# A second bank for turned probabilities, spare rooms for two inputs, and 14 products a tick in an attention and feed-forward kernel

## What was changed

- In FIRST, the probabilities of odd heads are turned into `score_ps`, those of even heads into `pt_ps`; a transpose waits for the low part of the head two before, and no longer for that of the head before. The last head of FIRST is turned and multiplied a tick sooner. `keep_busy` writes `turn_ps`, waits until that is read, and leaves out each fourth tick.
- In SECOND, the x of batch 2 is loaded at tick 4 into `y_in` and a part of `h_full`, that of batch 3 at tick 10 into the room of `p_parts`; both are normalised into `x_in`, at ticks 9 and 25 in place of 11 and 27. Their statistics are taken sooner too.
- `MM_TICK` of SECOND is 14 in place of 15; the last tick takes what is left of the 480 products. The turns of its last y tiles and its sums move behind.
- The second and third parts of the values are made a part of a tick to two parts later in all steps, and at the start ScalarE splits q and k ahead of the first piece of weights.

```diff
 FILLS = H_PAIR // 4
-LAG_T_FIRST, LAG_T, LAG_V = 2, 1, 3
+LAG_T, LAG_V = 1, 3
 PT, PT_LATER = 3, 4
 TICKS = H_PAIR + 6
-MM_TICK = {4: 15, 2: 15}
+MM_TICK = {4: 15, 2: 14}
 OVERLAP = 4
...
 VALUES_1 = {(4, 1): (0, 1), (13, 1): (1, 0), (18, 1): (1, 1), (28, 1): (2, 0)}
-VALUES_2 = {(t + 1, 2): which for (t, _), which in VALUES_1.items()}
-VALUES_3 = {(t + 2, 0): which for (t, _), which in VALUES_1.items()}
+VALUES_2 = {(t + 2, 1): which for (t, _), which in VALUES_1.items()}
+VALUES_3 = {(t + 2, 2): which for (t, _), which in VALUES_1.items()}
...
             {(36, 2): 0, (37, 0): 1, (37, 1): 2, (37, 2): 3})
-TAIL_SECOND = TAIL._replace(norm={(30, 1): 0, (32, 1): 1, (35, 1): 2, (35, 2): 3},
-                            turned={(31, 0): 0, (33, 0): 1, (35, 1): 2, (35, 2): 3},
-                            split={(31, 2): 0, (33, 2): 1, (36, 0): 2, (36, 1): 3})
-SUMS_SECOND = (36, 2)
-TAIL_FIRST = Tail({(34, 1): 1}, {(34, 2): 2, (35, 0): 3}, {(35, 0): 2, (35, 1): 3}, {(35, 0): 2, (35, 1): 3})
+TAIL_SECOND = TAIL._replace(norm={(30, 1): 0, (32, 1): 1, (35, 0): 2, (35, 1): 3},
+                            turned={(31, 0): 0, (33, 0): 1, (36, 0): 2, (36, 1): 3},
+                            split={(31, 2): 0, (33, 2): 1, (37, 1): 2, (37, 2): 3})
+SUMS_SECOND = (37, 2)
+TAIL_FIRST = Tail({(33, 1): 1}, {(34, 0): 2, (34, 1): 3}, {(34, 1): 2, (34, 2): 3}, {(34, 2): 2, (35, 0): 3})
 def tail(step):
     return TAIL_FIRST if step is FIRST else TAIL_SECOND if step is SECOND else TAIL
+SECOND_INPUT_STATS = {(6, 2): (1, 0), (7, 1): (1, 1), (18, 2): (2, 0), (19, 2): (2, 1)}
+SECOND_INPUT_MOMENTS = {(7, 2): 1, (20, 2): 2}
+SECOND_INPUT_NORM = {(9, 1): 1, (25, 1): 2}
 def inputs_of(step):
...
         return FIRST_INPUT_STATS, FIRST_INPUT_MOMENTS, FIRST_INPUT_NORM
+    if step is SECOND:
+        return SECOND_INPUT_STATS, SECOND_INPUT_MOMENTS, SECOND_INPUT_NORM
     return INPUT_STATS, INPUT_MOMENTS, INPUT_NORM
...
         neg_max = sb("neg_max", [P, 3, 2])
-        in_stats, y_stats = sb("in_stats", [P, 2, 6]), sb("y_stats", [P, 2, 4, 6])
+        in_stats, y_stats = sb("in_stats", [P, 2, 2, 6]), sb("y_stats", [P, 2, 4, 6])
         in_moments, y_moments = sb("in_moments", [P, 2, 2]), sb("y_moments", [P, T_PAIR, 2])
...
         x_next_loaded, ctx_next_loaded = sem("x_next_loaded"), sem("ctx_next_loaded")
+        x_early_loaded = sem("x_early_loaded")
         out_stored = sem("out_stored")
...
         def values_at(t, step):
+            if step is FIRST:
+                return [h for h in step.heads if t == min(h + LAG_V, H_PAIR + 1)]
             if not in_pairs(step):
...
-        def lag_t(step):
-            return LAG_T_FIRST if step is FIRST else LAG_T
+        def turned_at(t, step):
+            if step is FIRST:
+                return [h for h in step.heads if t == min(h + 2, H_PAIR)]
+            return [t - LAG_T] if t - LAG_T in step.heads else []
+        def pt_bank(n):
+            return score_ps if n < HEADS and n % 2 == 1 else pt_ps
         def probs_of(n):
...
-        def x_loaded(n):
-            return w_buffers[-1].rearrange("p (t d) -> p t d", t=2) if n == 1 else x_in
+        def x_loaded(n, tile):
+            if n == 1:
+                return w_buffers[-1].rearrange("p (t d) -> p t d", t=2)[:, tile]
+            if n == 2:
+                return y_in[:].rearrange("p (a d) -> p a d", a=2) if tile == 0 else h_full[:, :, 0:2 * P]
+            if n == 3:
+                return p_parts_room()[:, tile]
+            return x_in[:, tile]
+        def p_parts_room():
+            room = p_parts[:].rearrange("p a b n -> p (a b n)").bitcast(F32)
+            return room[:, 0:2 * dim].rearrange("p (t d) -> p t d", t=2)
+        def x_ready(n):
+            return {0: (x_in_loaded, 16), 1: (x_next_loaded, 16), 2: (x_early_loaded, 32), 3: (x_early_loaded, 48)}.get(
+                n, (x_in_loaded, 16 * (n - 2)))
         def loads(n):
...
         def ctx_of(n):
             if n == 1:
-                room = p_parts[:].rearrange("p a b n -> p (a b n)").bitcast(F32)
-                return room[:, 0:2 * dim].rearrange("p (t d) -> p t d", t=2)
+                return p_parts_room()
             return ctx_in[:]
         def ctx_block(n, tile, c):
...
                     sp.sem_inc(sp_passed, 1)
-                sp.dma_start(x_in[:], row(x_batch, n)).then_inc(x_in_loaded, 16)
+                if n not in (2, 3):
+                    sp.dma_start(x_in[:], row(x_batch, n)).then_inc(x_in_loaded, 16)
                 sp.dma_start(ctx_in[:], row(ctx_batch, n)).then_inc(ctx_loaded, 16)
+            def load_x_2():
+                sp.wait_ge(y_turned, tokens(0, T_PAIR - 1) + 1)
+                for tile in range(2):
+                    source = x_batch[2][:, tile]
+                    if tile == 1:
+                        source = source.rearrange("p (a d) -> p a d", a=2)
+                    sp.dma_start(y_in[:] if tile == 0 else x_loaded(2, 1), source).then_inc(x_early_loaded, 16)
+            def load_x_3():
+                sp.wait_ge(in_normed, 6)
+                sp.dma_start(p_parts_room(), row(x_batch, 3)).then_inc(x_early_loaded, 16)
             def load_batch_1():
-                sp.dma_start(x_loaded(1), row(x_batch, 1)).then_inc(x_next_loaded, 16)
+                sp.dma_start(w_buffers[-1].rearrange("p (t d) -> p t d", t=2), row(x_batch, 1)).then_inc(x_next_loaded, 16)
                 sp.dma_start(ctx_of(1), row(ctx_batch, 1)).then_inc(ctx_next_loaded, 16)
             def load_piece(n):
...
                     turn_probs(i, t - 1)
+                if step is SECOND and t == OVERLAP:
+                    load_x_2()
                 if t == 8 and step.batches >= 1:
                     load_batch(i, 1)
+                if step is SECOND and t == 10:
+                    load_x_3()
                 if t == 24 and step.batches == 2 and step is not FIRST:
...
         def _(pe):
-            def keep_busy():
-                pe.matmul(score_ps[:], ident[:].bitcast(BF16)[:, 0:P], mask[:].bitcast(BF16), start=True, stop=True)
+            def keep_busy(splits=0):
+                if splits:
+                    pe.wait_ge(turn_lo_done, splits)
+                pe.matmul(turn_ps[:], ident[:].bitcast(BF16)[:, 0:P], mask[:].bitcast(BF16), start=True, stop=True)
             def turn_qk(i, g):
...
                 pe.wait_ge(exp_done, 2 * n + 2)
-                if n:
+                if n > HEADS:
                     pe.wait_ge(p_lo_done, n)
+                elif n >= 2:
+                    pe.wait_ge(p_lo_done, n - 1)
                 for k in range(3):
-                    mm = pe.transpose(pt_ps[:, k * P:(k + 1) * P], probs_of(n)[:, k * P:(k + 1) * P], ident[:])
+                    mm = pe.transpose(pt_bank(n)[:, k * P:(k + 1) * P], probs_of(n)[:, k * P:(k + 1) * P], ident[:])
                 mm.then_inc(pt_done, 1)
             def values(i, t, room):
...
                     for n in range(WARM_TURN):
-                        keep_busy()
+                        keep_busy(fills(1, 1) + 1)
                 pe.wait_ge(y_normed, tokens(i, tile) + 1)
...
                     turn_qk(i, fill_at(t, step))
-                if part == 1 and on_pe(step) and t - lag_t(step) in step.heads:
-                    turn_probs(i, t - lag_t(step))
+                if part == 1 and on_pe(step):
+                    for h in turned_at(t, step):
+                        turn_probs(i, h)
                 if part == 1:
...
                     turn_qk(i, fill_at(t, step))
-                if step is FIRST and t < H_PAIR and part in WARM_PARTS:
-                    keep_busy()
-                if step is FIRST and H_PAIR <= t < H_PAIR + OVERLAP - 1:
-                    keep_busy()
-                    keep_busy()
+                if step is FIRST and t < H_PAIR and t % 4 and part in WARM_PARTS:
+                    keep_busy(fills(0, t // 4 + 1) + 1)
+                if step is FIRST and H_PAIR < t < H_PAIR + OVERLAP - 1:
+                    keep_busy(fills(1, 1) + 1)
+                    keep_busy(fills(1, 1) + 1)
                 if tail(step).turned.get((t, part)) in step.y_tiles:
...
         def _(dve):
+            def stats_counted(n):
+                return 2 * n + 2 + (1 if n >= 2 else 0)
             def input_stats(i, b, tile):
                 n = batch(i, b)
-                dve.wait_ge(x_next_loaded if n == 1 else x_in_loaded, loads(n))
-                dve.bn_stats(in_stats[:, tile, :], x_loaded(batch(i, b))[:, tile, :]).then_inc(in_stats_done, 1)
+                loaded, count = x_ready(n)
+                dve.wait_ge(loaded, count)
+                if (n, tile) == (2, 1):
+                    for half in range(2):
+                        dve.bn_stats(in_stats[:, tile, half], x_loaded(n, tile)[:, half]).then_inc(in_stats_done, 1)
+                    return
+                source = y_in[:] if (n, tile) == (2, 0) else x_loaded(n, tile)
```

(44 more changed lines are left out.)

## The program it belongs to

```python
x = x + attention(layernorm(x), ctx, ctx)         # 16 heads of 32, causal, scale 32 ** -0.5
h = layernorm(x)                                  # mean and variance over 512, eps 1e-5
x = x + (silu(h @ w_gate.T) * (h @ w_up.T)) @ w_down.T   # w_gate, w_up: 2048 x 512, w_down: 512 x 2048
```

## The kernel as it stood

| | |
|---|---|
| median of 3 runs | 1328.31 us (1323.55 to 1329.35) |
| profiled execution | 1325.08 us, span 1323.3 us |
| mean granted TensorE clock | 0.995 |
| busy in the span | PE 97%, DVE 66%, ACT 43%, POOL 32% |
| PE busy of each 10 us, from 0 to 60 us | 5.83, 7.15, 7.57, 6.44, 7.59, 8.55 |
| PE busy from 300 to 1300 us | 999.22 of 1000 us |

### One profiled run, no edit

The page is one execution under the profiler, slowest core; times in us unless marked ns, Lnnn a source line. Parts: engine busy times, 40 slices in busy tenths (PEclk is TensorE's granted clock), DMA queues, the critical chain, the costliest instruction groups (busy, mean ns, idle before and its releaser), DMA issues.

```text
span 1323.3 us, 23546 instructions
## 1 busy us (share of the span) xinstructions
PE 1289.1 (97%) x7719; PEld 1070.4 (81%) x7724; DVE 869.8 (66%) x2462; ACT 575.2 (43%) x1218; POOL 426.2 (32%) x464
## 2 busy tenths in 40 slices
PE   6789999999999999999999999999999999999998
PEld 3589878888888888888888888888888888888898
DVE  6777767676676766776676766767667776653312
ACT  5445444553455425544445525554254443421111
POOL 7679722332223312333123222333122331211111
PEclk9899999999999999999999999999999999999999
DMA  9599879795896959887698957979499875942353
GB/s 356 174 327 301 265 224 221 171 223 144 200 222 162 211 154 233 187 193 176 182 210 182 210 142 200 219 171 206 155 226 200 190 185 160 185 112 98 134 193 131
DMA packets 270744, 259.28 MB, mean 196 GB/s; under 512 B 183072, under 2 KB 213280, under 8 KB 270624
## 3 DMA queue, kind: packets, MB, share of 16 engines
q1 hardware_dynamic: 247744, 236.13, 68.1%
q10 hardware_dynamic: 22880, 21.65, 7.0%
HBM read 149.42 MB, written 20.97 MB: 129 GB/s over the span
## 4 chain that ended last, share of the span: by engine, by line
PE 89%; DVE 2%; DMA 2%; POOL 1%; SPq 1%; issue 1%; ACT 0%; ACTq 0%; DVEq 0%; POOLq 0%
PE gate_ps L945 26%; PE up_ps L945 26%; PE down_ps L923 25%; PE pv_ps L871 5%; PE score_ps L841 4%; PE turn_ps L809 2%; DMA x_in<-x_dram 1%; DMA raw<-p_parts 1%; DMA raw<-gu_dram 1%; SPq L540 1%; PE pt_ps L852 1%; PE up_ps L923 0%; DVE x_pairs L1158 0%; POOL gu_lo L1411 0%; PE turn_ps L891 0%
## 5 line engine op out<-in xcount | busy, mean ns | idle before, releaser
L1402 POOL TENSOR_TENSOR h_lo<-h_full,h_hi 128x512 fp32r<-128x512 f32 (+1 forms) x128 | 156.8, 1225 | 530.9 <-ACT h_hi L1312 530.9
L1235 ACT ACTIVATE probs<-probs,neg_max 128x128 f32<-128x128 f32 x502 | 206.0, 450 | 214.2 <-DVE neg_max L1080 207.5
L1312 ACT ACTIVATE h_hi<-h_full 128x512 fp32r<-128x512 f32 (+1 forms) x144 | 84.2, 585 | 344.4 <-DVE h_full L1142 343.3
L945 PE MATMUL gate_ps<-yt_hi,gu_hi 128*128 128x512 f32 (+1 forms) x576 | 213.7, 371 | 4.6 <-DVE h_full L1134 4.6
L945 PE MATMUL gate_ps<-yt_lo,gu_hi 128*128 128x512 f32 (+1 forms) x576 | 212.6, 369 | 0.0
L945 PE MATMUL up_ps<-yt_hi,gu_hi 128*128 128x512 f32 (+1 forms) x576 | 212.0, 368 | 0.0
L945 PE MATMUL up_ps<-yt_lo,gu_hi 128*128 128x512 f32 (+1 forms) x576 | 211.9, 368 | 0.0
L945 PE MATMUL gate_ps<-yt_hi,gu_lo 128*128 128x512 f32 (+1 forms) x552 | 208.9, 378 | 0.0
L945 PE MATMUL up_ps<-yt_hi,gu_lo 128*128 128x512 f32 (+1 forms) x552 | 208.0, 377 | 0.0
L923 PE MATMUL down_ps<-dn_hi,h_lo 128*128 128x512 f32 x498 | 198.3, 399 | 0.0
L923 PE MATMUL down_ps<-dn_hi,h_hi 128*128 128x512 f32 x498 | 197.3, 396 | 0.7
(11 more groups left out here) (128 smaller groups left out, 1988.9 us busy)
## 6 DMA issues: line engine op xcount, KB each, us to landing
gu_lo<-gu_lo_dram SPq DMA_DIRECT2D x128, 512.0 KB, 4.6
dn_lo<-dn_lo_dram SPq DMA_DIRECT2D x64, 512.0 KB, 3.9
stacks<-split SPq DMA_DIRECT2D x342, 64.0 KB, 2.5
stacks<-split ACTq DMA_DIRECT2D x318, 64.0 KB, 3.2
out_dram<-x_pairs SPq DMA_DIRECT2D x32, 256.0 KB, 4.5
x_in<-x_dram SPq DMA_DIRECT2D x15, 512.0 KB, 3.8
ctx_in<-ctx_dram SPq DMA_DIRECT2D x15, 512.0 KB, 4.8
raw<-gu_dram SPq DMA_DIRECT2D x14, 512.0 KB, 7.1
```

What stands on the lines that cost most here:

```text
L945: mm = pe.matmul((gate_ps, up_ps)[u][:, columns(step)], gu_lo_of(i, a)[:, u, k] if term == 2 else gu_hi[:, a, u, k], (yt_lo if term == 1 e ...
L1235: act.activation(p, p, ACT.Exp, bias=neg_max[:, heads(i, t) % 3, tile:tile + 1], scale=-1.0).then_inc(exp_done, 1)
L1312: act.activation(h_hi[:, j % per, columns(step)], h_full[:, j % 2, columns(step)], ACT.Copy).then_inc(h_hi_done, 1)
L1402: pool.tensor_tensor(h_lo[:, j % per, columns(step)], h_full[:, j % 2, columns(step)], h_hi[:, j % per, columns(step)].bitcast(F32), ALU.s ...
```

## Forecast, written ahead of the run

TensorE was taken to bound the later steps, with idle time to win only in the first 180 us or so. Terms 3 + 1 + 4 + 1 + 1.5, some 10.5 us, less 2, left 8 to 9 us: 1319.5 us, range 1313 to 1326.5.

## Measured

The edit hardly moved the run time (-0.26%).

The changed kernel takes 1321.39 us as the median of 20 runs (1317.89 to 1323.62), the kernel before 1324.32 us in the 20 runs beside them (1319.55 to 1329.35). The ratio is 0.9974 with a 95% interval from 0.9965 to 0.9982: 3.4 us faster, or 0.26%.

What follows compares the result with a forecast made beforehand.

Steps and rivals of the forecast that it cites:

- 3 + 1 us in the first step: First step: two banks take back about 3 of 9.0 us; earlier last head and sooner first split give 1 us.
- 4 us for the x of batch 3: Second step: early load gives back TensorE's idle 1.94 + 0.93 us and 1.7 us of clock, counted as 4 us.
- 1 us for that of batch 2: Second step: x of batch 2, whose norm arrives behind GpSimd work, gives about 1 us.
- 1.5 us for the 14 products a tick: Second step's last ticks, TensorE busy 2.40 of 5 us: more products left for them give about 1.5 us.
- 2 us for full DMA queues: Taken off the sum: DMA engines already busy 0.99 to 1.06; TensorE will meet low parts of weights sooner.
- The loop of the one bank: First step: a head's transposes wait for VectorE to empty the one bank, 9.0 us in ten waits.
- the clock as a risk of fewer warming products: First step: fewer warming products may lower the clock; with full queues and late products piling up, 1336 us.
- counted into 1 us: First step: the earlier last head and the sooner first split together give 1 us.

## Review

### Why the prediction was right in direction and wrong in size

The forecast was 8.8 us faster as the likeliest case (1319.5 us), from 3 + 1 us in the first step, 4 us for the x of batch 3, 1 us for that of batch 2 and 1.5 us for the 14 products a tick, less 2 us for full DMA queues. Measured were 3.4 us (ratio 0.9974, 0.9965 to 0.9982), which is faster but within the 0.5% that the forecast gave 31%; over 0.5% had been given 64%. That 1321.39 us lies in the forecast range of 1313 to 1326.5 us is in part luck: beside it the kernel before took 1324.32 us and not the 1328.31 of its first three runs, and so lies in that range itself. With 8.8 us taken off the 1324.32 the forecast would have been 1315.5 us, 5.9 too low.

- **The main cause.** The gain is that of the early load of the x of batch 3 and of the second bank, less what 14 products a tick cost; the x is likely the larger. It fell short of the forecast since the first step gave about half of its 4 us and the 14 products, forecast at 1.5 us gained, gave nothing. With the early loads of x alone the kernel took 1322.13 us against 1325.35 (ratio 0.9977, 3.0 us), with the first step's part alone 1323.54 us (0.9984, 2.1 us faster), and with 14 products a tick alone 1327.30 us (1.0013, 1.7 us slower). The product of the three ratios is 0.9974, the changed kernel's own. Each has an interval of about 0.13% to either side, so the order of the first two is likely, not certain, and that the product comes out to the last digit is partly chance. The later second and third parts of the values were in none of the three and not run by themselves.
- **The x of batch 3, forecast 4 us: 3.9 us in the trace.** The step was that VectorE, which works in order, waits for this x and TensorE for VectorE. Before, it was asked for at 133.32 us, landed 8.72 us later, and VectorE stood still for it for 2.21 us with the masking of the next head behind it. TensorE lost 1.94 and 0.93 us, and ran at a granted clock of 0.66 for 5 us. With both x early and nothing else changed, the four ticks around it (between two of TensorE's transposes of the normed x, which come every fourth tick) shrink from 17.46 to 13.56 us. That is 3.9 us, and the span is 4.3 us shorter.
- **The x of batch 2, forecast 1 us: 0.5 us at most.** With both x early and nothing else changed the lead at tick 12, where this x is used, was 0.49 us: TensorE's 1.57 us wait for it was gone, and a new one of 2.38 us stood before it, for VectorE, whose norm of this x waited for GpSimd behind the low parts of a weight. In the changed kernel the 1.57 us wait goes too, but the load now stands in the same queues as the weights (DMA share 0.99 before, 1.02 after, from 60 to 80 us): its two halves land 10.0 and 12.0 us after they are issued, VectorE, whose statistics wait for both halves, waits 2.3 us with the next heads' work behind it, and TensorE waits 2.4 us for VectorE at 77.23 us. The wait was moved 16 us forward. The Trainium skill, page "DMA: Bandwidth & Descriptors", section "Issuing engines are not separate DMA queues", says that copies issued by different engines all run on the same 16 DMA engines and interleave. The trace agrees as far as it goes: from 60 to 80 us 64 KB copies landed 7.9 us after their issue by SyncE and 6.8 us after their issue by ScalarE in the median, where the medians of the whole span are 2.5 and 3.2 us.
- **The first step, forecast 4 us: 2.1 us.** The loop of the one bank (the transposes of a head wait until VectorE has emptied it) was rightly seen. From the third to the sixth turn of the normed x the kernel with the first step's part alone needs 25.53 us in place of 31.11, 5.6 us less, more than was forecast. VectorE is then the fullest of the engines that a head passes through (busy 25.3 of the 30 us from 20 to 50 us, 21.7 before). Two losses were missing from the sum.

  First, the way to the third turn is longer, by 3.30 us in the changed kernel and by 2.5 to 3.8 us in all five kernels with the new first step. The forecast had named the clock as a risk of fewer warming products and put it at nothing. The warming products now wait until q and k are split, so the first behind the second turn starts at 16.16 us in place of 12.50, behind 1.42 us of idle time, and the first transposes of probabilities come at 17.41 us in place of 14.04 and take 0.85 us, at half clock, in place of 0.55. The granted clock from 10 to 20 us is 0.51 to 0.66 in these five kernels and 0.83 to 1.00 in the three without. No run undid this wait alone, so how the loss divides stays open. Timeline of TensorE, changed kernel and before:

```profile
16.16 1.46 PE L842 MATMUL turn_ps<-mask,ident 128*128 128x512 bf16 x3 [1.42 <-DVE stacks L1160]
17.41 0.85 PE L908 MATMUL pt_ps<-ident,probs 128*128 128x128 f32 x3
```

```profile
12.50 1.24 PE L788 MATMUL score_ps<-mask,ident 128*128 128x512 bf16 x4
14.04 0.55 PE L852 MATMUL pt_ps<-ident,probs 128*128 128x128 f32 x3 [0.29 <-ACT probs L1235]
```

  Second, a lead of 3.65 us at the last norm of batch 0 is 1.15 us at tick 4 of the second step, since the second step's second head, turned ahead of that norm before (56.41 us, the norm at 61.24), is now turned behind it (58.09 us, the norm at 57.59).

  What happens there in the changed kernel shows in ScalarE's timeline: it sits idle for 4.61 us until the second step's second head is turned, and then has copies to the stacks to issue ahead of and between the high parts of the norm's two tiles, `yt_hi`. VectorE waits for these high parts, and TensorE 1.81 us for VectorE. That ordering is read from the trace; no run undid it alone.

```profile
58.61 0.49 ACT L1351 ACTIVATE pt<-pt_ps 128x384 f16<-128x384 f32 x1 [4.61 <-PE pt_ps L908]
58.62 0.73 ACTq L572 DMA_DIRECT2D stacks<-gu_lo  x1
59.00 0.79 ACT L1309 ACTIVATE probs<-probs,neg_max 128x128 f32<-128x128 f32 x2
59.38 0.78 ACTq L572 DMA_DIRECT2D stacks<-gu_lo  x1
59.69 0.58 ACT L1340 ACTIVATE yt_hi<-score_ps 128x512 fp32r<-128x512 f32 x1
60.20 0.72 ACTq L572 DMA_DIRECT2D stacks<-gu_lo  x1
60.97 0.60 ACT L1340 ACTIVATE yt_hi<-turn_ps 128x512 fp32r<-128x512 f32 x1 [0.69 <-issue]
```

- **14 products a tick, forecast 1.5 us gained: at best nothing.** Alone they cost 1.7 us (0.1 to 3.3). The step that failed is that idle time filled at the end of the second step was counted and what the filling displaces was not. TensorE's wait for the last norm shrinks from 2.60 to 0.83 us. But the 22 products that are put off, some 2.9 us of work, are done behind it, and the first low parts of the next step, whose load waits for the last up products, then come 1.0 us late. A tick that is a product, 0.12 us, shorter also meets its data sooner: with 14 a tick alone TensorE's wait for the x of batch 2 grew from 1.57 to 1.97 us, the clock behind it was 0.88 from 93 to 107 us in place of 1.00, and the next four ticks took 1.0 us more. In the changed kernel the 14 bring a wait of 2.06 us for a stack and the one for the low parts, 0.91 us; with 15 a tick again both are gone. In its time the cost isn't resolved: with 15 a tick again the kernel measured 0.9971 of before, with 14 it is 0.9974, each within 0.1%. It did not ease the DMA queues in a way that could be measured.
- **The start.** That ScalarE splits q and k sooner was counted into 1 us; with the old start put back into the changed kernel, the time stayed within the noise (0.9972 of before, 0.9958 to 0.9986, against 0.9974).

### What to carry to other kernels

Before counting a wait as won, see what it waits for once it is gone: with a second bank TensorE's 9.0 us of waiting for VectorE to empty the first became 4.7 us of waiting for the low parts that VectorE makes, and a load moved forward into a stretch where the DMA share was 1 took its wait along. A load that an engine with in-order work needs is best moved far ahead of its use, as the x of batch 3 was, which landed 5.9 us after its issue at 86.4 us and is read at 113.5 us. Before a warming product is made to wait, see what stands behind it: here the first heads did. Compare marks that both traces have, one per few ticks: they show where a lead is won, lost, or only put off to the end of a step, which the sums of waits don't.

### What the runs showed of the hardware

Two norms of 128x512 float32 on VectorE took 1.00 us together in the three kernels where GpSimd waits until they are done. They took 2.10 us in three others, the kernel before among them, where GpSimd ran a subtraction of 1.13 us and a fill of 0.37 us beside them. They took 2.82 and 2.86 us in the last two, where a cast on GpSimd had begun before they ended too (at 8.25 and 8.33 us; at 9.11 to 9.19 us, behind them, in the three). The order of ScalarE's first work differs between the first three and the others as well. The Trainium skill, page "SBUF — State Buffer", section "SBUF: two separate sides", has it that VectorE and GpSimd share one pair of ports as an exclusive lock, which some operations of VectorE take, and that the loser "fully blocks"; that such a norm is an operation that takes the pair can't be seen here, but the doubling and more fits.

TensorE's granted clock from 10 to 20 us was 1.00 in the kernel before, 0.83 with x early alone and with 14 a tick alone, and 0.51 to 0.66 in the five kernels with the new first step. How long TensorE had been idle before its first turn does not account for it: the kernel before was idle 1.64 us there, behind 5.21 us of warming products, and the changed kernel with fewer warming products 1.59 us behind 5.60 us, at a clock of 0.52. What goes with it is when TensorE gets its first warming product behind the second turn: at 12.50 to 13.35 us in the first three, at 15.59 to 16.16 us, after 1.41 or 1.42 us of idle time, in the five. At the half clock the three transposes of a head took 0.85 us in place of 0.52. The five kernels differ in the bank of these products as well (`turn_ps` in place of `score_ps`), and no run changed one without the other.
